# Second attention's lead-in reordered, its keys' parts made in the first attention, four up-projections moved

## The chip, the cores and the metric

The kernel is one program on one core of a Trainium2 chip. Its metric is the device time of one execution in microseconds (us), lower is better. It uses all five engines: PE (TensorE, matmuls), DVE (VectorE), ACT (ScalarE), POOL (GpSimd) and SP (SyncE, which here only issues DMAs). Each engine runs its own row of instructions in order, and waits on semaphores for the others.

## What is computed

Four residual stages over x [16, 128, 256], with a context of the same shape. Layer norm is over the last axis, and each stage is scaled by a tanh gate.

```python
x = x + tanh(g_xattn[0]) * L0_xattn(layernorm(x), ctx, Wq, bq, Wk, bk, Wv, bv, Wo, bo)
x = x + tanh(g_ffn[0])   * L0_ffn(layernorm(x), ...)      # routed experts + shared
x = x + tanh(g_xattn[1]) * L1_xattn(layernorm(x), ctx, ctx, gamma)
x = x + tanh(g_ffn[1])   * L1_ffn(layernorm(x), ...)      # routed experts + shared

# L0_xattn: 16 heads of 8 channels; q = Wq x + bq, k = Wk c + bk, v = Wv c + bv
# L1_xattn: 8 heads of 16 channels; q = the normed x itself, k = v = the context itself
scores = einsum('bhkt,bhks->bhts', q, k) * scale
out = einsum('bhts,bhks->bhkt', softmax(scores), v)

# L0_ffn, 32 experts, 4 per token out of 4 of 8 groups, capacity 128
h = relu2(einsum('ecd,ehd->ech', xe, up_w))
ye = einsum('ech,edh->ecd', h, down_w)
routed = (ye[e_flat, pos] * topk_w).reshape(T, K, D).sum(axis=1)
shared = relu2(hidden_states @ shared_up_w.T) @ shared_down_w.T
```

## The kernel before

**Stages.** The program runs the first attention (L0, 16 heads), the first routed network (route, 32 experts, a shared part), the second attention (L1, 8 heads) and the second routed network, one after the other. The last steps of each attention carry the first work of the network behind it. Both attentions come from the same functions, `attention_sp`, `attention_pool`, `attention_act`, `attention_pe` and `attention_dve` (lines 173 to 665), one for each engine. Each is a loop over steps t, and within a step over the heads k (or pairs of heads m); step t works on several batches at different depth. No planner sets the order: it is the order in which these functions are written, with conditions on t and k.

**One batch of an attention.** The normed queries and the keys are split into three bf16 parts each: part 0 is the value cut to bf16, a residual is taken, cut again, and what is left is part 2 (`cut0`, `res1`, `cut1`, `res2`). Six DMAs (`spread`, line 156; `TERMS`, line 53) lay pairs of parts into a stack `QS`, rows k, k+8, k+16 ... of all heads, so that one bf16 matmul per head gives scores close to fp32. Rows 6 and 7 of each group of eight are for the shift and for ones (`holes`, line 2164). PE makes the scores for the row maximum (line 404), DVE reduces them (`mx`, line 566), PE transposes the maxima, ACT copies them out (`rows_out`, line 305), a DMA puts them into the stack as shift rows (line 197), PE makes the scores again, transposed and shifted (line 412), ACT takes the exponential (line 319) and PE multiplies by the values (line 447). There are four stacks; batch b uses number (b + 2) % 4 in L1.

**What is special in L1.** The input of batch b must first be completed: for each of four experts of a token POOL issues an indirect gather of rows of `ye` in HBM (line 268, `spare<-ye,GI`, four per batch, 64 in all; three buffers, so batch b needs the sums of batch b-3). DVE adds the four and adds them to X in three instructions (`gathered`, lines 575 to 579), takes the statistics (`statistics`, lines 552 to 558), POOL makes the inverse root (line 251), DVE norms (line 655), ACT makes the first cut (line 373), a residual is taken, ACT makes the second cut (line 376), and the last residual is taken; then the query DMAs can go. For batches 0 and 1 (`helped` = 2) DVE takes the residuals (`parts`, lines 588 and 592), of 256 columns; for the others POOL does (lines 279 and 288), of 512 columns, since queries and keys are split together there. The keys are the context: ACT copies it beside the queries (line 362) from a load of 128 KB. The keys' halves of batches 0 and 1 are split and spread during the experts (`keys_part`, `keys_left`, `keys_spread`).

**Places.** In L1 the maximum of head k of step t belongs to number 8t + k + 14, so batch 0's are at step -2, k = 2, and on. `gathered(t)` (line 117) tells how many gathers stand on POOL up to step t. DVE's places for sums, statistics and norm are conditions such as these:

```python
if k == {-2: 5, -1: 1}.get(t, 0) and within(bn):
    statistics(bn)
if k == {-2: 7, -1: 3}.get(t, 2) and within(b0):   # then the norm of b0 = t + 4
if t == -2 and k == 4 or t == -1 and k == 0:
    for i in range(3):
        gathered(t + 4, i)
if t == -1 and 4 <= k < 7:
    gathered(b7, k - 4)                            # b7 = t + 5
```

ACT makes both cuts of batch t + 4 in step t, at m = 1 behind `rows_out` and `values_out`, and at m = 2 behind the exponential.

**SP.** In each step SP issues, in this order: the context load, the query DMAs (with the reciprocals' rows between them in L0), the sums and values out (lines 221 and 224), the shift rows (in L1 at step -1 they are first), and one or two loads of weights for later.

**The first routed network.** `hidden` (line 860) makes the shared up-projection in 16 chunks, `down` (line 873) the shared down-projection in four groups. Chunks 12 to 15 and group 3 stand behind the experts, in `ffn0_pe_later` (line 883). `ffn0_pool` gathers the experts' rows (line 786); gather x waits for the transpose of expert x - 8 (`G.et`). An expert is two transposes (line 932), an up-projection (943) and a down-projection (951) on PE, a copy and a relu on ACT, a square and a scaling on DVE, and a store to `ye`. POOL's first gather of L1 waits for all these stores.

Of the kernel before, what the change touches and what calls it, by code (L numbers as in the profile page):

```python
# [15 lines left out]
P = 128  # L16
# [5 lines left out]
U = 4  # L22
# [37 lines left out]
class Layer:  # L60


    def __init__(self, name, H, R, sem, before=None, gathers=None):
# [92 lines left out]
def spread(e, A, M, b, k):  # L156

    QS, parts = M["QS"][A.stack(b)], M["QKs"][b % 2][:, :, :, :].rearrange("p k s t -> p (k s) t")
    i, j = TERMS[k]
    if not A.first and b < A.helped:  # L160
        spread_half(e, A, M, b, k, 0)
# [6 lines left out]
def spread_half(e, A, M, b, k, s):  # L168

    e.dma_start(M["QS"][A.stack(b)][k:121 + k:8, :, s, :], M["QKs"][b % 2][:, TERMS[k][s], s, :]).then_inc(A.sp[b % 2], 16)  # L170


def attention_sp(e, w, A, M, loads, behind_first=None):
# [4 lines left out]
    for t in A.steps():  # L178
        b0, b1, b2, b4, b5 = t + 4, t + 3, t + 1, t - 1, t - 2
        bc = b0 if A.first else b0 + 2  # L180
        if within(bc) and bc >= U:
            if A.first:
                w.wait_ge(A.vt, bc - U + 1)
                w.wait_ge(A.kp, bc - U + 1)
            else:
                w.wait_ge(A.kc, bc - U + 1 - A.helped)
            context_load(e, A, M, bc)
# [25 lines left out]
        if not A.first:  # L213
            if within(b2) and t != -1:
# [19 lines left out]
        elif t >= NB - 1:  # L234
            loads(e, w, t)


def attention_pool(e, w, A, M, meanwhile=lambda t: None):
    H = A.H

    for t in A.steps():
        b0 = t + 4
        bn, bx = (t + 5, t - 3) if A.first else (b0, -1)
        Q, S = M["QKc"][b0 % 2], M["QKs"][b0 % 2]
# [3 lines left out]
        if within(bn):  # L248
            w.wait_ge(A.ve, bn + 1)
            w.wait_ge(A.xn, bn - 1)  # L250
            e.tensor_tensor(M["rs"][bn % 2][:, :], M["ve"][bn % 2][:, :], M["mhalf"][:, :], ALU.pow).then_inc(A.rs, 1)  # L251
            if A.first and bn > 0:
                w.wait_ge(A.rs, bn + 1)
                w.wait_ge(A.kp, bn)
                e.tensor_scalar(M["Xn"][:, :], M["X"][:, bn, :], M["mv"][bn % 2][:, 0:1], M["rs"][bn % 2][:, 0:1],
                                ALU.subtract, ALU.mult).then_inc(A.xn, 1)
        split = within(b0) and not b0 < A.helped
        if split and A.first:

# [25 lines left out]
        if split:
            w.wait_ge(A.cut1, A.k0 + b0 + 1)
# [2106 lines left out]
```

## Time and profile before

| what | us |
|---|---|
| median of three runs | 750.27 |
| lowest and highest run | 743.76 and 753.16 |
| the profiled execution | 748.02 |
| its span, first to last instruction | 745.9 |
| PE busy | 657.5 (88%) |
| DVE busy | 529.1 (71%) |
| ACT busy | 379.0 (51%) |
| POOL busy | 321.6 (43%) |

Times in the trace are counted from the start of the span. The first attention lasts to about 250, the first routed network to about 357, the second attention to about 550. A busy share is an average over these stages, which have different limits. In a timeline, the bracket at the end of a row is the time that the engine sat idle ahead of it and what ended that time; a row marked x2 or x3 merges neighbours. `<-issue` is time in which the engine waited for nothing that the profile shows.

### The profile page before, as it was taken

The page shows a single profiled execution, that of the slowest core. Times are in us where ns is not written, and L with a number is a line of the kernel's source. Part 1 is how long each engine was busy: PE and PEld are TensorE (multiplying, and loading weights), DVE is VectorE, ACT ScalarE, POOL GpSimd, SP SyncE. Part 2 cuts the span into 40 slices and gives each one's busy share as a digit, 9 for nine tenths or more (in the row PEclk, how much of TensorE's full clock was granted, in tenths as well). Part 3 has the DMA queues.
Part 4 walks back from the last instruction along what each step waited for, and adds up shares of the span by engine and source line. Part 5 has one row for each costly group of instructions (what it writes and reads, how often), then busy time and mean ns, then how long its engine had stood idle before and what let it go on. Part 6 is the DMA issues. An engine that isn't in the chain of part 4 may idle for free.

```text
span 745.9 us, 13621 instructions
## 1 busy us (share of the span) xinstructions
PE 657.5 (88%) x4738; PEld 344.0 (46%) x4738; DVE 529.1 (71%) x1252; ACT 379.0 (51%) x630; POOL 321.6 (43%) x337
## 2 busy tenths in 40 slices
PE   3889999999999999989924788899979899999996
PEld 1233333333333347777502344444423367777763
DVE  3789989889888489656267899998934864333336
ACT  2058787887878444355323556776602213444420
POOL 3625344353202000376467878742100036777630
PEclk9999999999999999999955989999988999999999
DMA  6824344444410350076447688998450012222237
GB/s 164 186 80 120 107 100 124 118 134 138 123 56 26 124 177 14 11 226 193 149 120 177 180 187 218 214 203 196 147 160 29 2 32 67 87 87 88 69 105 261
DMA packets 106362, 93.23 MB, mean 125 GB/s; under 512 B 25205, under 2 KB 92954, under 8 KB 106104
## 3 DMA queue, kind: packets, MB, share of 16 engines
q1 hardware_dynamic: 93600, 67.67, 33.7%
q0 software_dynamic: 8352, 18.74, 9.2%
q10 hardware_dynamic: 4344, 5.97, 2.9%
q8 instruction: 38, 0.62, 0.4%
q14 instruction: 28, 0.23, 0.1%
HBM read 50.63 MB, written 16.01 MB: 89 GB/s over the span
## 4 chain that ended last, share of the span: by engine, by line
PE 56%; DVE 17%; issue 9%; POOL 8%; DMA 6%; ACT 2%; SPq 2%; POOLq 0%; ACTq 0%; DVEq 0%
PE O L447 10%; PE S L404 10%; PE ST L1547 6%; DVE mx L566 5%; POOL spare L268 5%; PE ST L1473 2%; PE M L1564 2%; PE ST L412 2%; PE S L1564 2%; DMA QS<-mxT 2%; PE M L496 2%; PE M L489 2%; PE M L472 1%; PE M L1493 1%; PE M L463 1%
## 5 line engine op out<-in xcount | busy, mean ns | idle before, releaser
L566 DVE TENSOR_REDUCE mx<-S 128x2 f32<-128x512 f32 x384 | 250.3, 683 | 33.8 <-PE S L404 31.8
L319 ACT ACTIVATE PX<-ST 128x1024 f32<-128x1024 f32 x192 | 195.9, 1022 | 86.5 <-PE ST L412 85.2
L404 PE MATMUL S<-QS 62*128 62x256 bf16 (+1 forms) x768 | 151.3, 292 | 41.0 <-DVE mx L566 32.2
L412 PE MATMUL ST<-QS 64*128 64x256 bf16 (+1 forms) x768 | 141.0, 278 | 6.3 <-DMA QS<-mxT 6.3
L447 PE MATMUL O<-PX,VA 128*32 128x256 f32 x1536 | 123.2, 393 | 0.2
L404 PEld LDWEIGHTS S<-QS 62*128 62x128 bf16 (+1 forms) x768 | 48.4, 97 | 158.1 <-DVE mx L566 103.7
L268 POOL DMA_INDIRECT spare<-ye,GI x64 | 67.1, 1048 | 25.5 <-issue 12.6
L412 PEld LDWEIGHTS ST<-QS 64*128 64x128 bf16 (+1 forms) x768 | 53.5, 97 | 22.1 <-issue 9.0
L1658 POOL DMA_INDIRECT PX<-xn,TI x39 | 39.8, 1020 | 53.5 <-DVE K1n L1847 38.0
L247 POOL TENSOR_TENSOR X<-X,rd 128x256 f32<-128x256 f32 x16 | 11.6, 726 | 112.5 <-ACT rd L328 112.5
L786 POOL DMA_INDIRECT PX<-xn,TI x32 | 33.6, 1049 | 53.5 <-DVE spare L1183 44.1
L1547 PE MATMUL ST<-EGU,Cb 128*128 x156 | 52.6, 460 | 0.3 <-ACT Cb L1615 0.3
L447 PEld LDWEIGHTS O<-PX,VA 128*32 128x32 f32 x1536 | 30.5, 108 | 41.4 <-issue 39.5
L1665 POOL DMA_INDIRECT yt<-QKc,DI x39 | 39.3, 1007 | 17.4 <-ACT QKc L1627 8.3
L279 POOL TENSOR_TENSOR QKc<-QKc,QKs 128x512 f32<-128x512 f32 x29 | 33.9, 1170 | 15.6 <-ACT QKs L373 14.2
L251 POOL TENSOR_TENSOR rs<-ve,mhalf 128x1 f32<-128x1 f32 x32 | 18.1, 567 | 50.9 <-DVE ve L558 50.6
L288 POOL TENSOR_TENSOR QKs<-QKc,QKs 128x512 bf16<-128x512 f32 x29 | 33.6, 1158 | 3.7 <-ACT QKs L376 2.2
L1547 PEld LDWEIGHTS ST<-EGU,Cb 128*128 128x128 f32 x156 | 26.6, 190 | 8.9 <-issue 0.6
L311 ACT ACTIVATE OS<-O 128x512 f32<-128x512 f32 x48 | 28.1, 585 | 2.2 <-PE O L447 2.2
L866 PE MATMUL ST<-QS,SU 128*128 128x512 f32 x64 | 28.7, 598 | 0.1
L1975 DVE TENSOR_TENSOR Xn<-ST,Xn 128x176 f32<-128x176 f32 x20 | 6.8, 341 | 30.5 <-ACT Xn L1620 30.5
L1603 ACT ACTIVATE QS<-ST 128x512 f32<-128x512 f32 (+1 forms) x12 | 7.0, 595 | 40.9 <-PE ST L1473 40.9
(303 smaller groups left out, 1102.2 us busy)
## 6 DMA issues: line engine op xcount, KB each, us to landing
QS<-QKs SPq DMA_DIRECT2D x177, 128.0 KB
EGU<-in_ew SPq DMA_DIRECT2D x16, 256.0 KB, 2.7
xn<-spare SPq DMA_DIRECT2D x8, 512.0 KB, 5.8
ye<-QKc SPq DMA_DIRECT2D x32, 128.0 KB
VA<-in_val SPq DMA_DIRECT2D x16, 256.0 KB, 4.1
spare<-yt SPq DMA_DIRECT2D x16, 256.0 KB, 6.6
Cb<-in_ctx SPq DMA_DIRECT2D x31, 128.0 KB, 2.5
on<-OS SPq DMA_DIRECT2D x27, 128.0 KB, 2.1
```

The source lines that it names most:

```text
L268: e.indirect_dma_start(out=M["GA"][b7 % 3][:, T * k:T * k + T], out_offset=None, in_=M["ye_d"], in_offset=bass.IndirectOffsetOnAxis(ap=M[" ...
L279: e.tensor_tensor(Q[:, :, :], Q[:, :, :], part_of(S, 0), ALU.subtract).then_inc(A.res1, 1)
L288: e.tensor_tensor(part_of(S, 2), Q[:, :, :], part_of(S, 1), ALU.subtract).then_inc(A.res2, 1)
L319: e.activation(M["PX"][pair % 4][:, :], M["ST"][pair % 2][:, :], ACT.Exp, scale=A.scale).then_inc(A.exp, 1)
L404: got = e.matmul(M["S"][n % 2][:, 256 * a:256 * a + 256], QS[:, 0, 128 * a:128 * a + 128], QS[:, 1, :], start=True, stop=True)
L412: got = e.matmul(M["ST"][(NP * t + k // 2) % 2][:, 512 * u + 256 * a:512 * u + 256 * a + 256], QS[:, 1, 128 * a:128 * a + 128], QS[:, 0, : ...
L447: got = e.matmul(M["O"][32 * u:32 * u + 32, 256 * (quad % 2):256 * (quad % 2) + 256], V[:, a, 4 * quad + u, :], M["PX"][pair % 4][:, 512 * ...
L566: e.tensor_reduce(M["mx"][b % 2][:, :, A.row_of_max(head)], M["S"][n % 2][:, :].rearrange("p (a s) -> p a s", a=2), AX.X, ALU.max, negate= ...
L786: e.indirect_dma_start(out=M["GX"][x % GATHERS], out_offset=None, in_=M["xn_d"], in_offset=bass.IndirectOffsetOnAxis(ap=M["TI"][:, x:x + 1 ...
L1547: got = e.matmul(BK[3 + 2 * (j % 2)][:, 0:2 * I1], M["XeT1"][j % 2][:, 128 * a:128 * a + 128], M["EGU"][:, bass.ds(expert[j], 1), a, :], s ...
L1658: e.indirect_dma_start(out=M["XE1"][i % TILES], out_offset=None, in_=M["xn1_d"], in_offset=bass.IndirectOffsetOnAxis(ap=M["TI1"][:, i:i + ...
L1665: e.indirect_dma_start(out=M["yt_d"], out_offset=bass.IndirectOffsetOnAxis(ap=M["DI1"][:, j:j + 1], axis=0), in_=M["YE"][j % 4][:, :], in_ ...
```

## The change

**Keys.** The keys' parts of all batches are now made during the first attention. POOL splits the context of batch t + 1 at the end of step t in four instructions of 256 columns (`keys` in `attention_pool`), SP stores six pieces of 64 KB per batch to a new HBM tensor `keys` (`keys_stored`), at the end of its step, and at steps 8 and 9 fills two rows of eight of that tensor (1 MB each). In L1 the stack is laid out so that the keys' half of a stack is one block, and SP loads it with one DMA of 512 KB per batch (`keys_loaded`); the first four are loaded during the experts. So in L1 only queries are split, with 256 columns for every cut and residual, and the six query DMAs are of 64 KB. The context load and copy in L1 go, as do `keys_part`, `keys_left` and `keys_spread`.

**Places.** DVE, ACT and POOL get tables in place of the conditions. The number is 8t + k on DVE and 4t + m on ACT; batches that are not in a table keep the old rule. DVE now takes the residuals of batches 0 to 3.

```diff
-        return {-5: 8, -4: 10, -3: 14, -2: 18, -1: 24, 0: 30, 1: 36}.get(t, ...)
+        return {-5: 8, -4: 12, -3: 16, -2: 20, -1: 24, 0: 32, 1: 36}.get(t, ...)
+    SUM = {2: -12, 3: -4, 4: 4, 5: 10, 6: 14}
+    STATISTICS = {2: -11, 3: -1, 4: 7, 5: 13, 6: 17}
+    NORM = {2: -9, 3: 1, 4: 9, 5: 15, 6: 20}
+    PARTS = {0: (-29, -28), 1: (-21, -20), 2: (-7, -5), 3: (4, 6)}
+    FIRST_PART = {3: 1, 4: 5, 5: 8, 6: 10}
+    SECOND_PART = {3: 2, 4: 6, 5: 9, 6: 11}
```

In `attention_pool` the gathers of steps -1 and 0 (the first four of each) stand ahead of the root, and the keys' parts are added:

```diff
+        ahead = 4 if not A.first and t in (-1, 0) else 0
+        for n in gathers[0:ahead]:
+            gather(n)
         if within(bn):
             w.wait_ge(A.ve, bn + 1)
...
-        split = within(b0) and not b0 < A.helped
+        split = within(b0) and b0 >= A.aided
...
+        if A.first and within(t + 1):
+            keys(t + 1)
...
+    def keys(b):
+        C, K, r = M["Cb"][b % U], M["KP"][b % 2], M["KR"]
+        w.wait_ge(A.ldc[b % U], 16 * (b // U + 1))
+        w.wait_ge(A.kept[b % 2], 96 * (b // 2))
+        w.wait_ge(A.keys, 4 * b)
+        e.tensor_copy(K[:, 0, :], C[:, :]).then_inc(A.keys, 1)
+        w.wait_ge(A.keys, 4 * b + 1)
+        e.tensor_tensor(r, C[:, :], K[:, 0, :], ALU.subtract).then_inc(A.keys, 1)
+        w.wait_ge(A.keys, 4 * b + 2)
+        e.tensor_copy(K[:, 1, :], r).then_inc(A.keys, 1)
+        w.wait_ge(A.keys, 4 * b + 3)
+        e.tensor_tensor(K[:, 2, :], r, K[:, 1, :], ALU.subtract).then_inc(A.keys, 1)
```

SP, in the two attentions:

```diff
+def keys_stored(e, w, A, M, b):
+    w.wait_ge(A.keys, 4 * (b + 1))
+    rows = M["keys_d"][b].rearrange("(i k) (g t) -> i g k t", k=8, g=8)
+    for k in range(6):
+        e.dma_start(rows[:, :, k, :], M["KW"][b % 2][:, TERMS[k][1], :]).then_inc(A.kept[b % 2], 16)
+def keys_loaded(e, A, M, b):
+    lo = 2048 * A.stack(b) + 1024
+    e.dma_start(M["QSall"][:, lo:lo + 1024], M["keys_d"][b]).then_inc(A.ldc[b % U], 16)
...
+        if not A.first and within(b1) and b1 >= U:
+            w.wait_ge(A.st, A.NP * (b1 - U + 1))
+            keys_loaded(e, A, M, b1)
+        rows_first = not A.first and -1 <= t <= 2
...
+        if A.first and within(t):
+            keys_stored(e, w, A, M, t)
```

**Up-projections.** Chunks 12 to 15 stand ahead of the experts, on PE and on ACT:

```diff
 def ffn0_pe_later(e, w, G, M):
-    w.wait_ge(G.er, E0)
-    hidden(e, w, G, M, 12, 13, 14, 15)
     w.wait_ge(G.ey, E0)
     down(e, w, G, M, 3)
...
     down(e, w, G, M, 2)
+    hidden(e, w, G, M, 12, 13, 14, 15)
     w.wait_ge(M["w_e"], 16 * EARLY)
     w.wait_ge(G.late, 16 * (PLACES - EARLY))
     for x in range(E0 + 2):
```

**How the rows of instructions move.** POOL at the start of the second attention, before (`rs` is a root, `spare<-ye,GI` a gather, `QKc` and `QKs` residuals):

```order
L268 DMA spare<-ye,GI 128x256 x8
L251 TENSOR_TENSOR rs0<-ve0,mhalf 128x1
L268 DMA spare<-ye,GI 128x256 x2
L251 TENSOR_TENSOR rs1<-ve1,mhalf 128x1
L268 DMA spare<-ye,GI 128x256 x4
L251 TENSOR_TENSOR rs0<-ve0,mhalf 128x1
L268 DMA spare<-ye,GI 128x256 x2
L279 TENSOR_TENSOR QKc0<-QKc0,QKs0 128x512
L268 DMA spare<-ye,GI 128x256
L288 TENSOR_TENSOR QKs0<-QKc0,QKs0 128x512
L268 DMA spare<-ye,GI 128x256
L251 TENSOR_TENSOR rs1<-ve1,mhalf 128x1
```

and after:

```order
L297 DMA spare<-ye,GI 128x256 x8
L309 TENSOR_TENSOR rs0<-ve0,mhalf 128x1
L297 DMA spare<-ye,GI 128x256 x4
L309 TENSOR_TENSOR rs1<-ve1,mhalf 128x1
L297 DMA spare<-ye,GI 128x256 x4
L309 TENSOR_TENSOR rs0<-ve0,mhalf 128x1
L297 DMA spare<-ye,GI 128x256 x8
L309 TENSOR_TENSOR rs1<-ve1,mhalf 128x1
L297 DMA spare<-ye,GI 128x256 x4
L309 TENSOR_TENSOR rs0<-ve0,mhalf 128x1
L297 DMA spare<-ye,GI 128x256 x2
L328 TENSOR_TENSOR QKc0<-QKc0,QKs0 128x256
```

Four gathers stand ahead of the roots of batches 1 and 2, eight ahead of batch 3's, and the residuals of batches 2 and 3 are gone; those that are left have 256 columns.

DVE around the start of batch 1's maxima (`mx1`), before (`mx` is a row maximum, `spare` and `X` the sums, `QKc<-X,mv` a norm):

```order
L566 TENSOR_REDUCE mx0<-S0 128x2
L575 TENSOR_TENSOR spare<-spare 128x512
L577 TENSOR_TENSOR spare<-spare 128x256
L579 TENSOR_TENSOR X<-X,spare 128x256
L566 TENSOR_REDUCE mx0<-S1 128x2
L552 BN_STATS st61<-X 128x6
L555 BN_AGGR mv1<-st61 128x2
L558 TENSOR_SCALAR ve1<-mv1 128x1
L566 TENSOR_REDUCE mx1<-S0 128x2
L566 TENSOR_REDUCE mx1<-S1 128x2
L655 TENSOR_SCALAR QKc1<-X,mv1,rs1 128x256
L566 TENSOR_REDUCE mx1<-S0 128x2
```

and after:

```order
L611 TENSOR_REDUCE mx0<-S0 128x2
L611 TENSOR_REDUCE mx0<-S1 128x2
L633 TENSOR_TENSOR QKc0<-QKc0,QKs0 128x256
L611 TENSOR_REDUCE mx1<-S0 128x2
L611 TENSOR_REDUCE mx1<-S1 128x2
L637 TENSOR_TENSOR QKs0<-QKc0,QKs0 128x256
L611 TENSOR_REDUCE mx1<-S0 128x2
L620 TENSOR_TENSOR spare<-spare 128x512
L611 TENSOR_REDUCE mx1<-S1 128x2
L622 TENSOR_TENSOR spare<-spare 128x256
L611 TENSOR_REDUCE mx1<-S0 128x2
L624 TENSOR_TENSOR X<-X,spare 128x256
```

Before, the sums of batch 3 and its statistics stood ahead of batch 1's first maximum; now they are spread among that batch's maxima, and the residuals of batch 2 come in around the first two.

ACT from the copy of batch 1's maxima on (`mxT1`), in step 0, before (`PX` is an exponential, `QKs<-QKc` a cut, `OS` the values out):

```order
L305 ACTIVATE mxT1<-M1 8x256
L373 ACTIVATE QKs0<-QKc0 128x512
L319 ACTIVATE PX<-ST0 128x1024
L376 ACTIVATE QKs0<-QKc0 128x512
L319 ACTIVATE PX<-ST1 128x1024
L319 ACTIVATE PX<-ST0 128x1024
L362 ACTIVATE QKc1<-Cb 128x256
L319 ACTIVATE PX<-ST1 128x1024
L305 ACTIVATE mxT0<-M1 8x256
L311 ACTIVATE OS<-O 128x512
L373 ACTIVATE QKs1<-QKc1 128x512
L319 ACTIVATE PX<-ST0 128x1024
```

and after:

```order
L351 ACTIVATE mxT1<-M1 8x256
L416 ACTIVATE QKs1<-QKc1 128x256
L365 ACTIVATE PX<-ST0 128x1024
L419 ACTIVATE QKs1<-QKc1 128x256
L365 ACTIVATE PX<-ST1 128x1024
L365 ACTIVATE PX<-ST0 128x1024
L365 ACTIVATE PX<-ST1 128x1024
L351 ACTIVATE mxT0<-M1 8x256
L357 ACTIVATE OS<-O 128x512
L416 ACTIVATE QKs0<-QKc0 128x256
L365 ACTIVATE PX<-ST0 128x1024
L419 ACTIVATE QKs0<-QKc0 128x256
```

The cuts behind `mxT1` were those of batch 4 and are now those of batch 3; batch 4's are those behind the next `mxT0` and `OS`, four exponentials later.

## Rows read from the trace of the kernel before

**Rows 1.** The page: span, and granted TensorE clock in 40 slices.
```profile
span 745.9 us, 13621 instructions
...
PEclk9999999999999999999955989999988999999999
```

**Rows 2.** Busy time by stretch; last: clock, DMA share, GB/s.
```profile
425.00:438.00 13.00, 9.51 (x70) 4.19 (x70) 10.76 (x18) 6.51 (x10) 9.72 (x11) 0.74 0.80 190
...
475.00:484.00 9.00, 8.05 (x75) 4.28 (x74) 8.81 (x19) 6.34 (x11) 7.07 (x8) 1.00 1.00 212
```

**Rows 3.** Timeline of POOL: start, length, line, operation, idle before it.
```profile
319.74 1.00 POOL L786 DMA_INDIRECT PX<-xn,TI  x1 [0.30 <-issue]
...
362.22 1.00 POOL L268 DMA_INDIRECT spare<-ye,GI  x1 [11.11 <-DMA ye<-QKc]
...
372.63 0.57 POOL L251 TENSOR_TENSOR rs<-ve,mhalf 128x1 f32<-128x1 f32 x1
...
377.37 0.57 POOL L251 TENSOR_TENSOR rs<-ve,mhalf 128x1 f32<-128x1 f32 x1 [1.21 <-DVE ve L558]
```

**Rows 4.** Timeline of DVE in the second attention, same columns.
```profile
380.69 2.08 DVE L566 TENSOR_REDUCE mx<-S 128x2 f32<-128x512 f32 x3 [0.42 <-PE S L404]
...
390.52 0.69 DVE L575 TENSOR_TENSOR spare<-spare 128x512 f32<-128x512 f32 x1 [2.78 <-DMA spare<-ye,GI]
...
424.85 1.28 DVE L566 TENSOR_REDUCE mx<-S 128x2 f32<-128x512 f32 x2
...
441.85 1.05 DVE L579 TENSOR_TENSOR X<-X,spare 128x256 f32<-128x256 f32 x1
...
445.68 1.28 DVE L566 TENSOR_REDUCE mx<-S 128x2 f32<-128x512 f32 x2
...
495.53 0.41 DVE L603 TENSOR_TENSOR on<-M,on 128x256 f32<-128x256 f32 x1
```

**Rows 5.** Row maxima on DVE by stretch; clock, DMA share, GB/s.
```profile
380.69:446.28 65.59, 31.58 (x49) 0.75 0.68 170
...
446.28:498.39 52.11, 32.07 (x50) 1.00 0.91 209
```

**Rows 6.** Timeline of PE, ahead of experts and second attention.
```profile
313.40 0.60 PE L932 MATMUL S<-ident,PX 128*128 128x128 f32 x4
...
357.53 7.13 PE L866 MATMUL ST<-QS,SU 128*128 128x512 f32 x16
...
380.06 1.01 PE L404 MATMUL S<-QS 126*128 126x256 bf16 x4 [6.82 <-DMA QS<-QKs]
```

**Rows 7.** The page's DMA issues: count, KB each, us to landing.
```profile
xn<-spare SPq DMA_DIRECT2D x8, 512.0 KB, 5.8
```

**Rows 8.** Busy time of one step of the first attention.
```profile
130.80:144.10 13.30, 12.93 (x143) 5.09 (x144) 11.90 (x25) 10.69 (x15) 6.00 (x7) 1.00 0.44 124
```

**Rows 9.** Timeline of POOL: an addition (first attention), two residuals (second).
```profile
148.06 0.73 POOL L247 TENSOR_TENSOR X<-X,rd 128x256 f32<-128x256 f32 x1 [6.50 <-ACT rd L328]
...
441.46 1.15 POOL L279 TENSOR_TENSOR QKc<-QKc,QKs 128x512 f32<-128x512 f32 x1 [0.95 <-ACT QKs L373]
...
495.47 1.16 POOL L288 TENSOR_TENSOR QKs<-QKc,QKs 128x512 bf16<-128x512 f32 x1 [0.74 <-ACT QKs L376]
```

**Rows 10.** Timeline of SyncE's issues, first attention, then second.
```profile
141.96 0.33 SPq L153 DMA_DIRECT2D Cb<-in_ctx  x1
...
146.29 1.90 SPq L165 DMA_DIRECT2D QS<-QKs  x3
...
375.65 2.13 SPq L170 DMA_DIRECT2D QS<-QKs  x3
...
402.53 3.91 SPq L165 DMA_DIRECT2D QS<-QKs  x6
...
413.77 3.89 SPq L165 DMA_DIRECT2D QS<-QKs  x6
```

**Rows 11.** Timeline of ACT: a first cut of the second attention.
```profile
417.37 0.63 ACT L373 ACTIVATE QKs<-QKc 128x512 bf16<-128x512 f32 x1
```

More of the change, by code:

```diff
@@ L156, in spread @@
 def spread(e, A, M, b, k):
-    QS, parts = M["QS"][A.stack(b)], M["QKs"][b % 2][:, :, :, :].rearrange("p k s t -> p (k s) t")
+    QS, parts = M["QS" + A.name][A.stack(b)], M["QKs"][b % 2][:, :, :, :].rearrange("p k s t -> p (k s) t")
     i, j = TERMS[k]
-    if not A.first and b < A.helped:
-        spread_half(e, A, M, b, k, 0)
+    if not A.first:
+        e.dma_start(QS[k:121 + k:8, :, 0, :], M["QKs"][b % 2][:, i, 0, :]).then_inc(A.sp[b % 2], 16)
         return
@@ L179, in attention_sp @@
         b0, b1, b2, b4, b5 = t + 4, t + 3, t + 1, t - 1, t - 2
[L180 to L187, printed above, removed]
+        if A.first and within(b0) and b0 >= U:
+            w.wait_ge(A.vt, b0 - U + 1)
+            w.wait_ge(A.kp, b0 - U + 1)
+            w.wait_ge(A.keys, 4 * (b0 - U + 1))
+            context_load(e, A, M, b0)
         def reciprocals():
@@ L213, in attention_sp @@
         if not A.first:
-            if within(b2) and t != -1:
+            if within(b2) and not rows_first:
                 shift_rows()
@@ L243, in attention_pool @@
         bn, bx = (t + 5, t - 3) if A.first else (b0, -1)
-        Q, S = M["QKc"][b0 % 2], M["QKs"][b0 % 2]
+        n = 2 if A.first else 1
+        Q, S = M["QKc"][b0 % 2][:, 0:n, :], M["QKs"][b0 % 2][:, :, 0:n, :]
         if within(bx):
@@ L642, in attention_dve @@
             else:
-                if k == {-2: 5, -1: 1}.get(t, 0) and within(bn):
-                    statistics(bn)
+                n = H * t + k
+                for b in range(NB):
+                    if n == A.STATISTICS.get(b, H * (b - 4)):
+                        statistics(b)
                 if k == (4 if A.late(b5) else 0) and within(b5):
@@ L729, in ffn0_sp, with stack_ready @@
     e.dma_start(rows[:, :, T:ROW0], M["wd"]).then_inc(G.wrow, 16)
-    keys = keys_spread(e, w, G, B, M, d, 0)
+    def stack_ready(b):
+        for k in range(2):
+            w.wait_ge(B.kept[k], 96 * NB // 2)
+        w.wait_ge(B.kept[2], 32)
+        keys_loaded(e, B, M, b)
+        for got in holes(e, M, d, B.stack(b), second=True):
+            got.then_inc(G.late, 16)
     for x in range(E0):
@@ L1084, in marks_dve @@
     w.wait_ge(G.sig, 1 if hi <= 8 else 2)
+    for k in range(2):
+        w.wait_ge(G.again[k], G.again0[k])
     step(e.tensor_tensor(sb, sc, M["bc"][:, :].unsqueeze(1).to_broadcast([P, N, E0]), ALU.add))
```

219 lines of the change are left out of this document (95 added, 124 removed).

## The prediction, made before the changed kernel was run

> **What bounds the kernel now.** I read the page first, then busy time by stretch, then the timelines around the start of the second attention, engine by engine. The span is 745.9 us and the profiled execution took 748.02, so 2.1 lie around the span; the three plain runs have a median of 750.27, 2.3 above it. The sum is made against 748.0. TensorE's granted clock stands at its lower level (1.2 of 2.4 GHz) in slices 21 and 22 of 40, that is from 373 to 410 us, and dips again in slice 24 [rows 1]. That is the lead-in of the second attention. From 425 to 438 PE is busy 9.5 of 13 us at a mean clock of 0.74; from 475 to 484 DVE works 8.8 of 9 [rows 2]. So the second attention is bound by DVE once it runs, and before that by a loop over POOL, DVE, ACT and the DMA queue. POOL is its hub: an indirect gather takes 1.00 us after 0.30 of issue, the first starts at 362.22, and there are 64, which is 83 us of one engine; between them stand the inverse roots, at 372.63 and 377.37 [rows 3].
>
> I number the steps by DVE's slots, n = 8t + k (step t, head k); the row maxima of batch b stand at slots 8b-14 to 8b-7. The first maximum is at 380.69. Batch 4 begins with the second of the pair that starts at 424.85, so near 425.4, and batch 6 with the second of the pair at 445.68, near 446.3 [rows 4]. The 48 maxima of six batches take 65.6 us there and the next 48 take 52.1, 8.7 a batch [rows 5]. So some 13.5 us are to be had in the lead-in and no more.
>
> **Up-projections of the last four chunks.** They take PE 7.13 us from 357.53 [rows 6], where they lie beside the wait for the gathers and nothing of the attention waits for them. In the new place PE reaches the first transpose of the experts 7 us later, near 320.5 where it was at 313.40 [rows 6]. POOL needs that transpose for its ninth gather, at 319.74 before [rows 3], so the gathers move by 1.2 us. The experts end at 357.5 now, and the stores of their last results release the attention's first gather; I take that it starts later by about as much. Bounds: 0 (twelve key DMAs and the key work of ACT and DVE leave that stage) and +3 (four loads of 512 KB come in; the nearest DMA of that size landed in 5.8 us [rows 7]). I take +1.0. PE then sits idle 15 us, not 7, ahead of the first scores.
>
> **Keys' parts in the first attention.** POOL gets four more instructions of 256 columns per batch; a two-input one of that size takes 0.73, so the four take up to 2.9 us. They stand in a hole of 6.48 to 6.50 us before the step's addition [rows 9], and PE is busy 12.93 of a step's 13.30 [rows 8]: cost 0. Could they block DVE? DVE's additions there have one input in PSUM. Such a one, L603 at 495.53, took 0.41 with POOL's L288 (from 495.47) running over all of it, while L579, both inputs in SBUF, took 1.05 when it met POOL's L279 of 441.46 [rows 4, 9]. So no. SyncE gets six stores of 64 KB. Its issues take 0.63 each (three in 1.90), so up to 3.8 us, and its hole runs from 142.29, the end of the context load, to 146.29 [rows 10]: 4.0. It fits, barely. Queued behind the stores are the next context load and the query DMAs, which have a step of room. I take 0; bounds 0 and +5 (0.4 per step for 13 steps).
>
> **The lead-in, by hand.** Gather start at +1.0.
> - Root 1 stands behind four gathers, not two: end of root 0 at 373.20, 0.2, four times 1.30, 0.05 make 378.45, where it was at 377.37 [rows 3], +1.1. The chain behind it (norm, cut, residual, cut, residual) took 3.3 us to the first maximum [rows 3, 4], which partly waited for PE; it moves by 0.7, with the late start to 382.4.
> - Batches 1 and 2: the sums of batches 3 and 4 no longer stand ahead of these maxima, so waits such as the 2.78 us ahead of 390.52 [rows 4] go. Counting DVE's own work, 0.6 per maximum, 1.3 per batch of sums, 0.75 of statistics, 0.35 per norm or residual, batch 2's maxima begin near 400; before, 406.2. Gain 6.
> - Batch 3 gives most of that back. ACT's first cut of it now stands behind two exponentials and a row copy, which need PE's slot 3, and DVE's last residual ends near 406.5. The query DMAs, which went at 402.53 [rows 10], go then. Six issues of 0.57 and a landing of 2.3 (issues from 375.65 for 2.13 us, PE's start at 380.06 [rows 6, 10]) make 412.2. Batch 3 begins near 412.8; before, 414.7. Gain 1.9.
> - Batch 4: ACT's first cut stands at its own slot 5, 2.7 us behind batch 3's first maximum, as the cut at 417.37 did [rows 11]. POOL's residual follows it, a gather, the second cut, the second residual (0.73 each for 1.17). The DMAs go at 418.9, before at 413.77 [rows 10], and land at 424.7. Batch 4 begins near 425.3; before, 425.4.
> - Batches 5 and 6: the same loop, DMAs at 429.0, batch 5 near 436. Norms 6 and 7 each wait 2 to 3 us for a root that POOL makes behind the last gather of its step. Batch 6 begins near 445.5; before, 446.3. Gain 0.8, the late start included.
>
> So the waits change their owner: the gathers are early, but for batches 3 to 5 the slack of the query DMAs, some 5 us before, is spent. Bounds of this term: -12 (nothing waits) and +5 (each of three landings a microsecond later and one more stretch at the lower clock).
>
> **Steady part.** POOL's two residuals of 1.17 us become about 0.73, ACT's cuts shorten and its context copy goes. On DVE one addition per batch loses up to 0.6 us to such a residual (1.05 for the 0.41 of its like, less where they overlap less [rows 4]); seven batches, half of it saved: -2.0. DVE is 98% busy there [rows 2], so little else can show. Bounds 0 and -4. The bytes stay: six transfers of 128 KB and 128 KB of context (896 KB) become six of 64 KB and one of 512 KB (896 KB). The two halves move 170 GB/s at a DMA share of 0.68 and 209 at 0.91 [rows 5]; by either ratio equal bytes are equal load, and I take nothing for it.
>
> By packets it would be 1536 of 512 B against 896, and a third of the load would go; the mean landing of the shift rows would shorten and the steady term double. The Trainium skill (DMA: Bandwidth & Descriptors, Specifications) puts full rate at 512 B and more per transfer, so by the page, too, there is nothing to gain.
>
> **Sum.** -0.8 at batch 6, -2.0 behind it, 0 in the first attention, all later stages as they are: 748.0 - 2.8 = 745.2. Against the median of the runs it would be 747.5. I name 746.
>
> **Rivals.**
> 1. The lead-in closes up: the batches follow each other at 8.7 us from the first maximum. For it: sums ahead of maxima and 1.17 us residuals in POOL's row, two of three sources of DVE's waits, are gone. Against it: the cuts' new slots. From 382.4, 48 maxima end at 434.5 for 446.3: -11.8, with -2.0 behind: 734.
> 2. Slower: root, norm, cut behind the exponentials and residual on POOL close into a loop longer than 8.7 us for batches 3 to 7, and PE, starved ahead of slots 10, 18 and 26, falls to the lower clock once more, as in 425 to 438, where 13 us went at a clock of 0.74 [rows 2]. It decides when ACT's first cut of batch 4 ends after 418. Price: 2 us more per batch for three batches and 3 for the clock, +9 on 745.2: 754. The Trainium skill says of gaps in general that a PE starved between bursts drops its clock and pays to come back (TensorE: Matmul & The Clock Gate, HAM oscillation); PE's idle 6.82 us ahead of 380.06 and the lower clock of slices 21 and 22 agree [rows 1, 6].
> 3. The first attention gets longer, because SyncE's row is full (12 to 13 of 13.3 us used) or the zero-fill of 2 MB at steps 8 and 9 delays shift rows: +0.4 for 13 steps on 745.2, 750; if a store's issue costs 1.0 us, 2.0 too much in each of 13 steps, 771.
>
> **Numbers.** Forecast 0.52, rival 1 0.22, rival 2 0.16, rival 3 0.10. The range for 8 in 10 goes from a microsecond or two below rival 1's time, since the steady term can double, to rival 2's: 732 to 755. About 2%, 735.3 and 765.3, is what a measurement of this kernel can tell from no change. Below lies a little over half of rival 1, 0.13; above only the tail of rival 3, 0.03; within, 0.84.
>
> **What would show it.** Right: the last expert gather 1.2 us later; the first maximum near 382; batch 2 begins about 6 us earlier, batch 3 only 2; PE waits for query DMAs (QS<-QKs) ahead of batches 3 and 4, which it did only ahead of batch 0 (6.82 us at 380.06 [rows 6]); ACT's first cut of batch 4 after 414; steps of the first attention of 13.30 us. Wrong: batches 2 to 6 at 9 us each or less, or DVE still waiting for gathers, or first-attention steps over 13.4 us.

## The result, and the profile after

The changed kernel takes 764.37 us (median of ten runs, 760.73 to 767.52) against 750.31 for the kernel before (ten runs): ratio 1.019, 95% interval 1.016 to 1.022. That is slower, by 14 us (the whole interval lies above 1), where I had named 746 and a range of 732 to 755. The profiled execution has a span of 763.8 us where it was 745.9, so 17.9 us are to be found.

The starts of each batch's first row maximum show where. I read them from DVE's timeline in both traces, with the first gather of the second attention from POOL's (us, from the start of the span):

| place | before | after | difference |
|---|---|---|---|
| first attention, batch 2 | 46.56 | 46.78 | +0.2 |
| batch 6 | 98.18 | 100.40 | +2.2 |
| batch 10 | 151.37 | 153.59 | +2.2 |
| batch 12 | 177.97 | 192.38 | +14.4 |
| end of its last maximum | 228.95 | 243.50 | +14.55 |
| second attention, first gather | 362.22 | 379.27 | +17.05 |
| batch 0 | 380.69 | 398.38 | +17.7 |
| batch 2 | 406.18 | 415.49 | +9.3 |
| batch 3 | 414.71 | 427.52 | +12.8 |
| batch 4 | 425.44 | 442.31 | +16.9 |
| batch 6 | 446.28 | 464.00 | +17.7 |
| end of the last maximum | 529.65 | 547.82 | +18.2 |

Most of the loss stands in the first attention, a stage whose arithmetic the change hardly touches, and most of that in two steps, 8 and 9. The page of the changed kernel shows it as a lower clock in slices 9 and 10, which the kernel before did not have [rows 1]. Busy time by stretch, the first 13.3 us of step 8 against the step ahead of it, and then two stretches of the second attention's lead-in (columns as in [rows 8]):

```profile
span 763.8 us, 13736 instructions
...
PEclk9999999988999999999965879999987999999999
```

```profile
143.90:157.20 13.30, 12.92 (x145) 5.08 (x143) 11.90 (x25) 10.69 (x15) 8.09 (x12) 1.00 0.62 173
157.20:170.50 13.30, 9.50 (x87) 3.42 (x85) 8.18 (x18) 6.68 (x9) 4.42 (x8) 0.82 0.88 240
425.00:440.00 15.00, 9.18 (x66) 3.92 (x66) 10.36 (x20) 5.85 (x9) 7.13 (x8) 0.73 0.40 120
440.00:455.00 15.00, 10.17 (x73) 4.73 (x73) 8.20 (x20) 5.70 (x9) 8.58 (x11) 0.73 0.52 152
```

An ordinary step is what it was: 12.92 us of PE in 13.30, POOL's busy time up from 6.00 to 8.09 in its hole. In step 8 everything falls but the DMA share, which rises to 0.88. PE's timeline says what it waited for, and SyncE's what had been issued:

```profile
163.64 0.67 PE L517 MATMUL M<-Xn,Wq 128*128 128x256 f32 x2 [0.20 <-ACT rd L375]
167.91 1.22 PE L519 MATMUL M<-Cb,Wk 128*128 128x256 f32 x2 [3.60 <-DMA Cb<-in_ctx]
...
187.48 1.22 PE L519 MATMUL M<-Cb,Wk 128*128 128x256 f32 x2 [4.06 <-DMA Cb<-in_ctx]
...
397.51 1.01 PE L447 MATMUL S<-QS 126*128 126x256 bf16 x4 [13.85 <-DMA QS<-QKs]
...
426.87 0.61 PE L447 MATMUL S<-QS 126*128 126x256 bf16 x2 [4.45 <-DMA QS<-QKs]
...
441.67 0.61 PE L447 MATMUL S<-QS 126*128 126x256 bf16 x2 [3.39 <-DMA QS<-QKs]
```

```profile
156.22 0.61 SPq L2223 DMA_DIRECT2D keys<-in_hole  x1
156.87 0.60 SPq L2226 DMA_DIRECT2D EGU<-in_ew  x1
157.51 0.43 SPq L2178 DMA_DIRECT2D SD<-in_SD  x1
157.98 5.29 SPq L188 DMA_DIRECT2D keys<-spare  x6
163.39 0.67 SPq L168 DMA_DIRECT2D Cb<-in_ctx  x1
```

The wait is for a context load of 128 KB. In the kernel before SyncE issued it at 155.44 and PE used it at 161.92:

```profile
155.44 0.37 SPq L153 DMA_DIRECT2D Cb<-in_ctx  x1
```

```profile
161.92 0.59 PE L474 MATMUL M<-Cb,Wk 128*128 128x256 f32 x2
```

So it had 6.5 us, of which a landing takes 2.6 in the middle. That slack of 4 us, not "a step of room", is what six stores and the fill were put ahead of. In an ordinary step of the changed kernel the load (2.2 us to landing in the middle) still comes all but in time: four short waits of PE's weight loads, 1.8 us in all, stand beside the two long ones. At steps 8 and 9 it takes up to 5.5, behind 1 MB of fill, 256 and 512 KB of weights and six stores. PE then starts again at the lower clock (0.50 from 168 to 172, 0.82 over the stretch above). The lines on the context load:

```profile
  PEld M L519: 10.3, 6
  PE M L519: 7.7, 2
...
DMA to landing us min/median/max: 2.2/2.2/5.5
```

In the second attention the lead-in went much as drawn up to batch 3, counted from its own start. Batch 2 came 5.2 us earlier once the 14.55 are taken off. But batches 3 to 6 follow each other at 14.8, 12.6 and 9.1 us, at a clock of 0.73 where the stretch in [rows 2] had 0.74 for a shorter time. ACT's timeline around the cuts of batch 4 (L416 the first, L419 the second) and the second cut of batch 5, and POOL's around the residuals:

```profile
429.92 1.02 ACT L365 ACTIVATE PX<-ST 128x1024 f32<-128x1024 f32 x1 [6.43 <-PE ST L455]
431.45 0.37 ACT L351 ACTIVATE mxT<-M 8x256 bf16<-8x256 f32 x1 [0.51 <-PE M L527]
431.73 0.57 ACT L357 ACTIVATE OS<-O 128x512 f32<-128x512 f32 x1
432.21 0.40 ACT L416 ACTIVATE QKs<-QKc 128x256 bf16<-128x256 f32 x1
...
439.23 0.41 ACT L416 ACTIVATE QKs<-QKc 128x256 bf16<-128x256 f32 x1
444.72 1.02 ACT L365 ACTIVATE PX<-ST 128x1024 f32<-128x1024 f32 x1 [5.08 <-PE ST L455]
...
446.76 0.40 ACT L419 ACTIVATE QKs<-QKc 128x256 bf16<-128x256 f32 x1
```

```profile
432.69 0.74 POOL L328 TENSOR_TENSOR QKc<-QKc,QKs 128x256 f32<-128x256 f32 x1 [7.02 <-ACT QKs L416]
...
440.11 0.68 POOL L328 TENSOR_TENSOR QKc<-QKc,QKs 128x256 f32<-128x256 f32 x1
...
447.25 0.66 POOL L337 TENSOR_TENSOR QKs<-QKc,QKs 128x256 bf16<-128x256 f32 x1 [5.28 <-ACT QKs L419]
```

DVE had normed batch 4 at 423.61 to 424.0. Its first cut came 8.2 us later, behind an exponential that waited 6.43 for PE, while PE waited 4.45 for the queries of batch 3. The second cut of batch 5 was ready to go when POOL's residual ended at 440.8 and ran at 446.76, behind an exponential that waited 5.08 for PE and two copies.

### The profile page after: what moved, and what is told of

Same layout as the page of the kernel before. It is cut to its first block, busy times and chain, and to the rows that moved or that the text cites. A ratio compares the mean times of both kernels' runs of the same rounds, so it can differ in the third digit from the quotient of the medians.

```text
span 763.8 us, 13736 instructions
## 1 busy us (share of the span) xinstructions
PE 666.1 (87%) x4738; PEld 347.8 (46%) x4738; DVE 522.4 (68%) x1252; ACT 368.8 (48%) x612; POOL 338.9 (44%) x397
## 4 chain that ended last, share of the span: by engine, by line
PE 56%; DVE 13%; issue 8%; DMA 8%; SPq 7%; POOL 5%; ACT 3%; ACTq 0%; POOLq 0%; DVEq 0%
PE O L492 9%; PE S L447 9%; PE ST L1555 6%; POOL spare L297 4%; DVE mx L611 3%; PE ST L455 3%; SPq L188 3%; DMA QS<-mxT 3%; DMA Cb<-in_ctx 2%; PE ST L1481 2%; PE M L1572 2%; PE S L1572 2%; PE M L541 2%; PE ST L975 2%; PE M L534 2%
## 5 line engine op out<-in xcount | busy, mean ns | idle before, releaser
L447 PE MATMUL S<-QS 62*128 62x256 bf16 (+1 forms) x768 | 155.2, 299 | 45.7 <-DMA QS<-QKs 24.3
L455 PE MATMUL ST<-QS 64*128 64x256 bf16 (+1 forms) x768 | 144.9, 284 | 4.5 <-DMA QS<-mxT 4.5
L492 PE MATMUL O<-PX,VA 128*32 128x256 f32 x1536 | 127.1, 405 | 0.2
L297 POOL DMA_INDIRECT spare<-ye,GI x64 | 66.7, 1042 | 26.6 <-issue 13.5
L455 PEld LDWEIGHTS ST<-QS 64*128 64x128 bf16 (+1 forms) x768 | 55.1, 98 | 20.6 <-issue 9.0
L328 POOL TENSOR_TENSOR QKc<-QKc,QKs 128x512 f32<-128x512 f32 (+1 forms) x27 | 26.2, 971 | 23.9 <-ACT QKs L416 22.5
L1555 PEld LDWEIGHTS ST<-EGU,Cb 128*128 128x128 f32 x156 | 26.6, 190 | 8.9 <-issue 0.6
L337 POOL TENSOR_TENSOR QKs<-QKc,QKs 128x512 bf16<-128x512 f32 (+1 forms) x27 | 25.6, 949 | 8.3 <-ACT QKs L419 6.9
L1643 POOL TENSOR_TENSOR frs<-fve,mhalf 128x4 f32<-128x4 f32 x4 | 4.0, 1010 | 53.7 <-DVE fve L1876 53.7
```

The source lines that it names most:

```text
L297: e.indirect_dma_start(out=M["GA"][b7 % 3][:, T * k:T * k + T], out_offset=None, in_=M["ye_d"], in_offset=bass.IndirectOffsetOnAxis(ap=M[" ...
L447: got = e.matmul(M["S"][n % 2][:, 256 * a:256 * a + 256], QS[:, 0, 128 * a:128 * a + 128], QS[:, 1, :], start=True, stop=True)
L455: got = e.matmul(M["ST"][(NP * t + k // 2) % 2][:, 512 * u + 256 * a:512 * u + 256 * a + 256], QS[:, 1, 128 * a:128 * a + 128], QS[:, 0, : ...
L492: got = e.matmul(M["O"][32 * u:32 * u + 32, 256 * (quad % 2):256 * (quad % 2) + 256], V[:, a, 4 * quad + u, :], M["PX"][pair % 4][:, 512 * ...
L1555: got = e.matmul(BK[3 + 2 * (j % 2)][:, 0:2 * I1], M["XeT1"][j % 2][:, 128 * a:128 * a + 128], M["EGU"][:, bass.ds(expert[j], 1), a, :], s ...
```

## The experiments

All edits are to the changed kernel unless it says otherwise. Times of a table row are from its profile; medians and ratios against the kernel before are from the plain runs beside it. The kernel before had a median of 747.83 beside the runs named a, 749.26 beside those named b and 751.39 beside those named c, so kernels of different letters are compared by their ratios.

**The first attention.** Two ways to relieve the context load: move the fills, or move the load.

```diff
-            if n in (8, 9):
+            if n in (14, 15):
```

> The changed kernel, with the two 1 MB fills of the keys tensor at steps 14 and 15 of the first attention, behind the last context load, and not at steps 8 and 9. Theory A (a fill ahead of the context load makes TensorE wait for the context at steps 8 and 9): steps 8 and 9 become 13.3 us again, the first attention ends 12.3 us earlier, about 752. Rival B (the six stores fill SyncE's row and every step is near its limit; the fills only add their issue): at most 1.2 us are gained, 763. The 2.2 us lost by step 7 stay under both.

758.42 us, ratio 1.015 (1.009 to 1.020). Steps 8 and 9 are 13.3 us again, and the maxima end 4.3 us later than before instead of 14.55: theory A's price for those steps. But by the medians only 6 us of it reach the end, by the ratios 3, where 752 was expected. From the last maximum to the first expert row gathered it took 83.1 us where it was 79.2: DVE now waits 5.8 us for the last batches' values (`on<-OS`), which share the queue with the fills in their new place. Another 4.2 us went between that gather and the first one of the second attention, for which no cause was found.

```diff
+        if A.first and within(t - 1):
+            keys_stored(e, w, A, M, t - 1)
...
-        if A.first and within(t):
-            keys_stored(e, w, A, M, t)
```

(the first piece stands right behind the context load)

> The changed kernel, with the context load of a step issued ahead of the six stores of keys' parts, not behind them; the fills stay at steps 8 and 9. Theory A (the load was pushed 4 us later, of 4.4 us of slack): the 2.2 us of steps 2 to 7 go, and of the 12.3 us of steps 8 and 9 nearly all, since the load is 4 to 5 us earlier: about 750 to 752. Rival C (the fill's own bytes hold up the load in the DMA engines, whatever SyncE's order): the 2.2 us go, steps 8 and 9 still lose 6 us or more: 757 to 762.

758.84, ratio 1.016 (1.009 to 1.024). Batch 10 begins 0.9 us late where it was 2.2 (0.5 of it there at the first batch already), but steps 8 and 9 still lose 10.8: rival C. PE waits for the same load, though it is issued at 158.80 and not at 163.39:

```profile
156.96 0.61 SPq L2223 DMA_DIRECT2D keys<-in_hole  x1
157.61 0.60 SPq L2226 DMA_DIRECT2D EGU<-in_ew  x1
158.26 0.43 SPq L2178 DMA_DIRECT2D SD<-in_SD  x1
158.80 0.68 SPq L168 DMA_DIRECT2D Cb<-in_ctx  x1
```

```profile
167.67 1.22 PE L519 MATMUL M<-Cb,Wk 128*128 128x256 f32 x2 [4.72 <-DMA Cb<-in_ctx]
```

The issues of that stretch with size and us to landing, in a2_load_first and then the two loads of weights in c2_fills_only (below), where no fill stands ahead of them:

```profile
keys<-in_hole SPq DMA_DIRECT2D x1, 1024.0 KB, 7.4
SD<-in_SD SPq DMA_DIRECT2D x1, 512.0 KB, 9.0
...
EGU<-in_ew SPq DMA_DIRECT2D x1, 256.0 KB, 8.3
...
Cb<-in_ctx SPq DMA_DIRECT2D x1, 128.0 KB, 8.8
```

```profile
SD<-in_SD SPq DMA_DIRECT2D x1, 512.0 KB, 4.4
...
EGU<-in_ew SPq DMA_DIRECT2D x1, 256.0 KB, 2.5
```

Issued 1.8 us behind the fill, the load of 128 KB takes 8.8 us to land. So my theory A was half right: the place of the load behind the stores costs little at those steps (they lose 12.2 us with it there), and the bytes ahead of it the rest. The Trainium skill states that descriptors are taken in ring order on each DMA engine (DMA: Bandwidth & Descriptors, Queues, rings and completion order); a small load issued behind 1.75 MB then waits for its share of them, and these 8.8 us against 2.2 agree.

Last, the fills alone, moved to the routing, where SyncE issues nothing for 21 us behind them:

```diff
-            if n in (8, 9):
-                e.dma_start(M["keys_d"]...[n - 2], ...).then_inc(X.again[2], 16)
...
+    for k in (6, 7):
+        e.dma_start(M["keys_d"]...[k], ...).then_inc(B.kept[2], 16)
     w.wait_ge(G.dve, G.at["wd"])
```

> The changed kernel with one edit: the two 1 MB fills in the routing, behind the stores of the normed rows. The context load stays behind the six stores. Theory K (the fills alone made TensorE wait for the context at steps 8 and 9; SyncE's order matters only beside them): the first attention's maxima end 2 to 2.7 us later than in the kernel before, as in b1_fills_loads where the load is first; whole about 752 to 753. Theory A (the load's lost slack costs by itself): 4 us later or more.

756.00, ratio 1.006 (1.002 to 1.009): the ratio falls from 1.019, so some 10 us of the 14 are back by this edit alone; 752 to 753 was expected. Steps 8 and 9 take 26.7 us together where the kernel before has 26.6, with the load still behind the stores: it is the fills that made them long. The maxima end 3.4 us later than before, between the two expectations: 2.2 by batch 7 and 1.2 by batch 13, in small waits for the context (3.5 us of PE's weight loads, five times). In the five kernels below with the load first such waits are 1.3 us or less, yet their first attention still ends 0.9 to 3.2 us late, of which 0.4 to 0.7 are there at the first batch and the rest is lost between batches 2 and 5. What costs it there I didn't settle.

**The way to the second attention.**

> The changed kernel, with the up-projections of chunks 12 to 15 behind the experts again (on TensorE and ScalarE), and so the key loads of batches 2 and 3 behind them too. Theory D (the move pays for the late ninth gather and for TensorE's backlog through the experts): the gathers of the second attention start 2 to 2.5 us earlier after the first attention's end, 132.7 us behind the last maximum of the first attention as in the kernel before, and the whole is 2 us faster, 762. Rival E (the key loads of 512 KB hold up the stores of the experts' results): the start moves by 1 us or less.

762.25, ratio 1.019 (1.014 to 1.025). The ninth expert gather is back where it was, 90.8 us behind the last maximum (before 90.8, changed 92.5), so that part of theory D holds. The first gather of the second attention is not: 135.7 us behind the last maximum, where the changed kernel has 135.8 and the kernel before 133.3 (the expectation says 132.7). That is rival E's number, in an inconclusive run: the key loads of batches 2 and 3 had moved as well, PE waited 2.6 us for an expert's row, and the same stretch took 137.5 and 140.8 us in a2_load_first and a4_cuts_early, whose code there is the changed kernel's.

Then three DMA moves at once: the fills in the routing, the context load first, and the four key loads behind the last expert:

```diff
-        if x in (12, 13):
-            w.wait_ge(G.up, 4 * NGRP)
-            stack_ready(x - 10)
-        if x in (PLACES - 4, PLACES):
-            w.wait_ge(G.ed, x)
-            stack_ready((x - PLACES + 4) // 4)
...
+    w.wait_ge(G.ed, E0)
+    for b in range(4):
+        stack_ready(b)
```

> The changed kernel with three moves of DMA issues alone: the context load ahead of the six stores of keys' parts; the two 1 MB fills in the routing, behind the stores of the normed rows; the four key loads of 512 KB behind the last expert's down-projection. Theory H (DMA placement is what the change lost in the first three stages): the first attention ends 0.5 us later than in the kernel before where it ended 14.6 later; DVE waits under 1 us for the stores of the experts' results, where it waited 6; from the end of the first attention's maxima to the second attention's first gather 135 us (133.3 before, 135.8 changed), what is left being the late ninth gather; about 751. Rival: the fills or the loads come back elsewhere (the first scores of the second attention wait for the keys, or the expert rows wait for the fills): 756 or more.

755.07, ratio 1.006 (1.003 to 1.009), where 751 was expected. It has the ratio of the kernel with the fills moved alone, so the other two moves gain nothing on the whole. The maxima end 2.2 us late, not 0.5. The stretch to the first gather takes 135.8 us where 135 was expected, but the changed kernel has 135.8 as well: DVE still waits 5.1 us for stores of the experts' results with no key load among them. And 22.4 us go from the first gather to the first maximum, where the changed kernel has 19.1: as the rival has it, the loads came back there.

Who makes DVE wait shows over all the profiles. In seven of the eight with the up-projections ahead of the experts it waits 5.0 to 7.2 us for these stores (1.3 in b2_and_cuts), whether key loads stand there or not; in the three with them behind, 0, 0 and 0.3, the last with two key loads among the experts. DVE's waits in the changed kernel and in c1_split_loads (us, times, longest):

```profile
DVE QKc L1339 <- DMA ye<-QKc: 6.2, 7, 2.4
```

```profile
DVE QKc L1342 <- DMA ye<-QKc: 0.3, 1, 0.3
```

So this wait goes with the place of the up-projections, and not with the key loads. How, I can only argue: PE makes the first transpose of the experts 12.2 us behind the first gather where it was 5.3, with gathers waiting for it, and works them off at 1.1 to 1.2 us each where POOL gathers one in 1.30; the stores of 128 KB then follow each other at 1.2 us for 1.4. (b2_and_cuts has the same backlog and waits 1.3 us alone, which I can't explain.)

What the move costs the start of the second attention shows roughly. From the last maximum to its first gather it takes 133.9 to 140.8 us in the profiles with the up-projections ahead of the experts (143.9 in a1_fill_late, whose fills stand close by), and 131.2 to 135.7 in the four with them behind. That is 3 us between the means, in a stretch whose scatter is larger. Rival E isn't out for the start: c1_split_loads, with two key loads back among the experts, has it 1.6 us later than b3_and_ups.

**The cuts.**

```diff
-    PARTS = {0: (-29, -28), 1: (-21, -20), 2: (-7, -5), 3: (4, 6)}
-    FIRST_PART = {3: 1, 4: 5, 5: 8, 6: 10}
-    SECOND_PART = {3: 2, 4: 6, 5: 9, 6: 11}
+    PARTS = {0: (-29, -28), 1: (-21, -20), 2: (-7, -5), 3: (3, 5)}
+    FIRST_PART = {3: 0, 4: 4, 5: 8, 6: 10}
+    SECOND_PART = {3: 1, 4: 4, 5: 8, 6: 11}
```

> The changed kernel, with ScalarE's cuts of batches 3 to 5 up to one or two slots earlier (first: 3 at 0, 4 at 4, 5 at 8; second: 3 at 1, 4 at 4, 5 at 8) and DVE's residuals of batch 3 at slots 3 and 5. Theory F (the cuts behind exponentials closed the loop; batches 3 to 5 wait for query DMAs that wait for them): batch 3 begins 1.5 us earlier, batch 4 some 6.8, batch 6 some 8, and the whole is 6 to 8 us faster, 757. Rival G (the gathers and roots set the pace behind it): 2 us or less, 762.

759.86, ratio 1.015 (1.009 to 1.022). From first to last maximum it is 142.9 us where it was 149.4: the 6.5 us are of theory F's size, with batch 3 2.5, batch 4 5.7 and batch 6 5.2 earlier behind batch 0 (expected 1.5, 6.8 and 8). The residual that waited 7.02 us for ACT now waits for nothing. The clock over the same 30 us of the trace is 0.89 for 0.73; counted from its own first maximum, which is 5.4 us later, the two stretches have 0.77 and 0.95:

```profile
428.88 0.42 ACT L416 ACTIVATE QKs<-QKc 128x256 bf16<-128x256 f32 x1 [0.53 <-DVE QKc L702]
```

```profile
430.54 0.68 POOL L328 TENSOR_TENSOR QKc<-QKc,QKs 128x256 f32<-128x256 f32 x1
```

```profile
425.00:440.00 15.00, 10.63 (x90) 5.11 (x86) 12.40 (x27) 6.96 (x10) 10.20 (x11) 0.89 0.56 166
440.00:455.00 15.00, 12.11 (x102) 5.86 (x102) 12.48 (x27) 8.45 (x13) 12.04 (x14) 0.89 0.65 181
```

The ratio fell by 0.4% only, 3 us, where the expectation was 6 to 8; in this profile 5.0 us more went between the last maximum of the first attention and the first gather, where the code is the same. So such stages scatter by some 5 us from one profile to the next, and the gain was tried again on b1_fills_loads:

> The kernel b1_fills_loads with the earlier cuts and residuals of batches 3 to 5 as in a4_cuts_early. Theory F (the cuts closed the loop): from the first maximum to the last of the second attention 143 us as in a4_cuts_early, where the changed kernel has 149.4 and the kernel before 149.0: 745, faster than the kernel before by 3. Rival G (other limits come up): 148 us or more.

742.57, ratio 0.990 (0.984 to 0.995): faster than the kernel before, and 12.5 us below b1_fills_loads. From first to last maximum it is 141.1 us for 148.1, which is 7.0 of the 11.3 us between the two profiles; of the rest 1.9 stand ahead of the first gather and 2.8 behind the last maximum, where no code differs.

> The kernel b1_fills_loads with the places of sums, statistics, norms, cuts, residuals and gathers of the kernel before in the second attention, the keys' parts still made in the first. Theory F (the new places of the cuts cost what the earlier sums gained, and the rest of the gain is the smaller residuals): from the first to the last maximum 147 us, 2 under the kernel before; batch 2 begins 25 us behind batch 0, as before (25.5; changed 17.1). Rival: the new places do help on the whole, and this kernel takes 150 us or more there.

754.16, ratio 1.006 (1.003 to 1.010). 147.1 us from first to last maximum, batch 2 24.0 us behind batch 0, as theory F has it. Against the six kernels that have the change's places (146.9 to 149.4, in the mean 148.1) this makes the new places worth nothing on the whole: what batch 2 gains is given back by batch 6.

**Two versions on top.** b3_and_ups puts the up-projections behind the experts again, and c1_split_loads moves the key loads of batches 0 and 1 back among them:

> The kernel b2_and_cuts with the up-projections of chunks 12 to 15 behind the experts again. Theory D (with the key loads out of the way, the late ninth gather is what the up-projections' new place costs): the first gather of the second attention starts 1.7 us earlier than in b2_and_cuts and the whole is 1.7 us faster. Rival: their 7 us of TensorE behind the experts, with the key loads behind them as well, delay the first scores: no gain or a loss of up to 3 us.

> The kernel b3_and_ups with the key loads of batches 0 and 1 at experts 28 and 32 again, as in the changed kernel, and only those of batches 2 and 3 behind the experts. Theory J (four loads at the first gathers' side cost the first maximum 3.5 us: 22.4 to 23.4 us from first gather to first maximum, where the changed kernel has 19.1): from first gather to first maximum about 21, the first gather up to 1 us later, whole 740 to 741. Rival: the loads among the last experts cost the stores as much as is gained: 742 or more.

b3_and_ups: 741.86, ratio 0.987 (0.982 to 0.992). The first gather stands 131.2 us behind the last maximum, 2.7 less than in b2_and_cuts, but over the medians the gain is 0.7, which these runs can't tell from nothing (1.7 was expected). POOL's wait for the transpose ahead of the ninth gather is the part that is certain:

```profile
323.54 0.99 POOL L819 DMA_INDIRECT PX<-xn,TI  x1 [1.99 <-PE S L965]
```

in b2_and_cuts, as in the changed kernel (1.99 at 336.00), and 0.30 in b3_and_ups. c1_split_loads: 741.97, ratio 0.985 (0.978 to 0.992). First gather to first maximum is 20.4 us for 23.4, as theory J has it, but the first gather came 1.6 later, and the whole is again the same within the noise: the rival's account. All three beat the kernel before by 1.0 to 1.5%.

## Why the prediction was wrong

**Keys' parts in the first attention: the step that failed.** I took 0 with +5 as the upper bound, and it was +14.55. Two steps took 19.1 and 19.7 us, where one over 13.4 was my own sign of being wrong. I had fitted the stores into SyncE's hole (they fit: ordinary steps stay at 13.30) and written of the context load behind them that it had "a step of room". It had 6.5 us from issue to use, and the rows to see it, an issue at 155.44 and PE's first use at 161.92, were in the trace. The fills of 1 MB stand in no term of my sum. Their bytes are the larger part: steps 8 and 9 lose 10.8 us with the load ahead of the stores (a2_load_first), 12.2 with it behind, and 0.1 with the fills gone (c2_fills_only), where 3.4 of the 14.55 are left. My rival 3 named the fill at steps 8 and 9, but with shift rows as its victim and 0.4 us per step as its price.

**Up-projections.** The ninth gather came 1.7 us later for the 1.2 I had, the second attention's first gather 2.5 later for 1.0. The late transpose was as I had it. I had not priced the backlog behind it, and DVE waits for stores where it is (6.2 us for 0.6 before). How much of the 2.5 is theirs stays open: the place is worth 3 us in the mean of the profiles, 2.7 between b2_and_cuts and b3_and_ups, and 0.7 between their medians.

**The lead-in.** (Root 1's sum has a slip of 0.2: its terms give 378.65.) From its own first gather, first maximum at 19.1 us (forecast 19.2), batch 2 at 36.2 (36.8), batch 3 at 48.3 (49.6), batch 4 at 63.0 (62.1). PE waited for query DMAs ahead of batches 3 and 4 (4.45 and 3.39 us), as the test for it said. Then the forecast missed: batch 5 at 75.6 (72.8) and batch 6 at 84.7 (82.3). I had followed the first cut of batch 4 and not the second of batch 5, which stood for 6 us behind an exponential that waited for PE, a row copy and a values copy. From its own first gather the lead-in to batch 6 took 0.7 us more than before where I had 1.8 less. That is the loop of rival 2, smaller than I priced it, and without its condition: the first cut of batch 4 ended at 432.6, which is 416.6 once the start is moved to where I had it, and not after 418. The earlier cuts of a4_cuts_early and b2_and_cuts, 6.5 and 7.0 us shorter, show that the cuts' places closed it. Rival 1, by its numbers 133.5 us from first to last maximum (52.1 and 81.4), was wrong for the tables as they are; with the earlier cuts the four kernels take 139.9 to 144.0, a third to three fifths of its gain on 149.0.

**The steady part.** From batch 6 on, -2.0 forecast, +0.45 in this profile. Seven final additions did shorten, by 2.6 us in all. The groups on DVE from batch 6 to the last maximum, before and after:

```profile
L566 DVE TENSOR_REDUCE mx<-S 128x2 f32<-128x512 f32 x81 | 54.1, 680 | 4.9 <-PE S L404 4.1
L579 DVE TENSOR_TENSOR X<-X,spare 128x256 f32<-128x256 f32 x7 | 6.0, 856 | 0.0
```

```profile
L611 DVE TENSOR_REDUCE mx<-S 128x2 f32<-128x512 f32 x81 | 54.2, 681 | 7.5 <-PE S L447 7.1
...
L624 DVE TENSOR_TENSOR X<-X,spare 128x256 f32<-128x256 f32 x7 | 3.4, 492 | 0.0
```

Three microseconds came back as waits for PE's scores. Over the five other kernels with the change's places the same stretch took 81.2 to 83.1 us (83.4 before), so the term is nearer -1, and this profile is at the slow end. I also took equal bytes for equal load. The mean DMA share over batches 6 to 10 was 0.83 at 218 GB/s where it had been 0.92 at 211: 512 KB in rows of 4 KB cost the engines less than the pieces they replace (in that stretch of the changed trace a packet of 512 B took 36 ns in the mean and one of 4 KB 207, for eight times the bytes). Nor were the packets before all of 512 B: from 413 to 420, while one batch's query transfers ran, 929 of 512 B and 248 of 1 KB went. The Trainium skill puts full rate at 512 B and more (DMA: Bandwidth & Descriptors, Specifications); by that nothing would have changed, and the measurement decides. I saw nothing in the time that hung on it.

**Sum.** +14.55, +2.5, +0.7 to batch 6, +0.45 behind it and -0.3 later make 17.9; forecast were 0, +1.0, -1.8, -2.0 and 0. Without the first term the profiled execution, 765.58 us, would have taken 751.0, for the 745.2 of the sum.

## What to carry to other kernels

A hole in an issuing engine's row says that instructions fit, not that what is queued behind them has time: for each transfer that is pushed back, read its issue and its first use, and subtract the landing. A large transfer is priced by its bytes ahead of the next small one that someone waits for, and belongs where the DMA engines are idle; here one move of 2 MB was worth some 10 us. When work is spread over tables of places, follow every link of the chain (norm, cut, residual, second cut, residual, DMA) for each batch: cuts a slot or two too late gave back what the earlier sums had gained, and seven numbers moved by one or two slots were worth 6.5 and 7.0 us in the two pairs of profiles.

## What the runs showed of the hardware

A context load of 128 KB that lands in 2.2 us took 8.8 when it was issued 1.8 us behind a fill of 1 MB and right behind 768 KB of weights; those weights landed in 8.3 and 9.0 us there and in 2.5 and 4.4 without the fill. PE, idle for 3.6 to 4.7 us in a stage that otherwise runs at the full clock, came back at the lower one (0.50 from 168 to 172 in the changed kernel; over longer stretches the mean is 0.66, from 166 to 176 in a2_load_first, and 0.82, over the 13.3 us of step 8 above). And stages whose code is the same differed by up to 5 us between profiles, so an edit worth 1 or 2 us shows only where the trace has its wait.
